# Weighting the experts' second biases on GpSimd instead of multiplying them in on TensorE

## The edit

GpSimd's plan loses the cutting of the parts and gains a piece `c_eb` for each image, behind the ranking of the same image (for image 1 also behind `c_ln3.2`). The biases come in already repeated on all 128 partitions, as 384 numbers per partition of the input pack `last`, where they were 3 numbers per partition of the pack `ffn`. `c_ym0` and `c_ym1` wait for `c_eb` and start from its sum. TensorE's and ScalarE's plans lose `bias_turn` and `bias_put`; all other pieces keep their order.

```diff
 PLAN_POOL
-a_ln.2 bias_cut.0 a_ln2.0 ... c_ln3.0 c_ln3.1 c_rank.0 c_rank.1 c_ln3.2 c_rank.2
+a_ln.2 a_ln2.0 ... c_ln3.0 c_ln3.1 c_rank.0 c_eb.0 c_rank.1 c_ln3.2 c_eb.1 c_rank.2 c_eb.2
...
+            def c_eb(i):
+
+                pool.wait_ge(*at("c_gt", i))
+                if i == 0:
+                    pool.wait_ge(sem("in5"), 16 * len(L5))
+                own.link(g.tensor_tensor(be2_gated[:], gates[:, i % 2].to_broadcast([P, TILES, EXPERTS, C]),
+                                         bass.AP(be2.tensor, be2.offset, [be2.ap[0], [0, TILES], be2.ap[1], be2.ap[2]]), ALU.mult))
+                own.link(g.tensor_tensor(be2_gated[:, :, 0:2], be2_gated[:, :, 0:2], be2_gated[:, :, 2:4], ALU.add))
+                own.link(g.tensor_tensor(be2_gated[:, :, 0], be2_gated[:, :, 0], be2_gated[:, :, 1], ALU.add))
+                g.tensor_tensor(acc[:, i], be2_gated[:, :, 0], x_all[:, i], ALU.add).then_inc(sem("c_eb"), 1)
...
 def c_ym(i, h):
                 dve.wait_ge(*at("c_gt", i))
+                dve.wait_ge(*at("c_eb", i))
...
-                        so_far = acc[:, i, t, :] if done >= TILES else x_all[:, i, t, :]
-                        v.scalar_tensor_tensor(acc[:, i, t, :], ps[:, 2, cols_of(2 * t + e)], gates[...], so_far,
+                        v.scalar_tensor_tensor(acc[:, i, t, :], ps[:, 2, cols_of(2 * t + e)], gates[...], acc[:, i, t, :],
...
 def c_dn(i, k):
                 if k % 3 == 0:
                     banks.take([2], "c_o", i, 2 * TILES * (k // 3 + 1))
-                    if i == 0 and k == 0:
-                        pe.wait_ge(sem("be2_set"), 1)
-                    n = TILES * 2 * C
-                    part = be2p[0:PARTS, 2 * C * (k // 3):2 * C * (k // 3) + 2 * C]
-                    both = bass.AP(part.tensor, part.offset, [part.ap[0], [0, TILES], part.ap[1]])
-                    mm(ps[:, 2, 0:n].rearrange("p (t n) -> p t n", t=TILES), onesb[0:PARTS, :], both, True, False)
...
-                        ins = mm(..., we2[:, e, mt, :], False, k % 3 == 2 and x == 1 and t == TILES - 1)
+                        ins = mm(..., we2[:, e, mt, :], k % 3 == 0 and x == 0 and t == 0, k % 3 == 2 and x == 1 and t == TILES - 1)
```

More of the change, by code:

```diff
@@ L88 @@
 a_qkv.2 a_nm.0 a_stt0.0 a_tk.1 a_stt1.0 a_tq.1 a_pv0.0 a_s0.1 a_s1.1 a_pv1.0 a_osel.0 a_nm.1 a_stt0.1 a_ont.0 a_tk.2 a_proj.0
-a_tq.2 a_stt1.1 a_s0.2 a_x2t.0 bias_turn.0 a_s1.2 a_y1.0 a_pv0.1 a_pv1.1 a_nm.2 a_osel.1 a_stt0.2 a_ont.1 a_stt1.2 a_proj.1
-a_pv0.2 a_pv1.2 a_osel.2 a_ont.2 a_x2t.1 a_proj.2 a_y1.1 a_x2t.2 a_y1.2 gam1.2 w2m.0 w2m.1 w2m.2 gam2.2 yt.0 yt.1 c_xt.0 c_q.0
-yt.2 c_conv.0 c_xt.1 c_tq.0 c_xt.2 c_q.1 c_tt.0 c_offs.0 c_conv.1 c_conv.2 c_tt.1 c_sel0.0 c_offs.1 c_tt.2 c_sel1.0 c_sel2.0
@@ L92 @@
[L92 to L99, removed]
+a_tq.2 a_stt1.1 a_s0.2 a_x2t.0 a_s1.2 a_y1.0 a_pv0.1 a_pv1.1 a_nm.2 a_osel.1 a_stt0.2 a_ont.1 a_stt1.2 a_proj.1 a_pv0.2 a_pv1.2
@@ new lines @@
+a_osel.2 a_ont.2 a_x2t.1 a_proj.2 a_y1.1 a_x2t.2 a_y1.2 gam1.2 w2m.0 w2m.1 w2m.2 gam2.2 yt.0 yt.1 c_xt.0 c_q.0 yt.2 c_conv.0
+c_xt.1 c_tq.0 c_xt.2 c_q.1 c_tt.0 c_offs.0 c_conv.1 c_conv.2 c_tt.1 c_sel0.0 c_offs.1 c_tt.2 c_sel1.0 c_sel2.0 c_offs.2 c_sm.0
+c_sel0.1 c_kv.0 c_sel1.1 c_sel2.1 c_tq.1 c_sel0.2 c_sm.1 c_sel1.2 c_tk.0 c_sel2.2 c_s0.0 c_s1.0 c_kv.1 c_q.2 c_s2.0 c_s3.0
+c_sm.2 c_s4.0 c_tk.1 c_s5.0 c_s0.1 c_s1.1 c_q2.0 c_stt0.0 c_stt1.0 c_stt2.0 c_tq.2 c_stt3.0 c_pv0.0 c_stt4.0 c_stt5.0 c_pv1.0
@@ new lines @@
+c_s2.1 c_s3.1 c_pv2.0 c_s4.1 c_osel.0 c_s5.1 c_kv.2 c_ont.0 c_q2.1 c_proj.0 c_stt0.1 c_stt1.1 c_tk.2 c_stt2.1 c_stt3.1 c_x3t.0
+c_pv0.1 c_stt4.1 c_up0.0 c_stt5.1 c_pv1.1 c_s0.2 c_s1.2 c_pv2.1 c_up1.0 c_gate.0 c_s2.2 c_s3.2 c_up2.0 c_osel.1 c_up3.0 c_s4.2
+c_ont.1 c_up4.0 c_proj.1 c_up5.0 c_s5.2 c_dn0.0 c_dn1.0 c_q2.2 c_x3t.1 c_dn2.0 c_stt0.2 c_stt1.2 c_gate.1 c_up0.1 c_stt2.2
+c_up1.1 c_stt3.2 c_pv0.2 c_stt4.2 c_stt5.2 c_dn3.0 c_pv1.2 c_pv2.2 c_dn4.0 c_osel.2 c_up2.1 c_dn5.0 c_ont.2 c_up3.1 c_proj.2
@@ L100 @@
+c_up4.1 c_dn0.1 c_dn1.1 c_up5.1 c_x3t.2 c_dn2.1 c_gate.2 c_up0.2 c_dn3.1 c_dn4.1 c_dn5.1 c_up1.2 c_up2.2 c_dn0.2 c_up3.2 c_dn1.2
+c_dn2.2 c_up4.2 c_up5.2 c_dn3.2 c_dn4.2 c_dn5.2
 """
@@ L104 @@
 conv_weights.0 a_mid.1 signs_1.0 a_sq.2 a_exp0.0 a_kt.1 a_exp1.0 a_qt.1 a_hi.2 a_ot.0 a_mid.2 a_oc.0 a_kt.2 a_exp0.1 a_qt.2
[L105 to L111, removed]
+a_exp1.1 a_x2c.0 a_y1c.0 a_ot.1 a_oc.1 a_exp0.2 a_exp1.2 a_ot.2 a_oc.2 a_x2c.1 a_y1c.1 a_x2c.2 a_y1c.2 signs_2.0 gelu_table.0
+gelus.2 b_y2.0 b_y2.1 b_y2.2 c_xnt.0 c_xp.0 c_qh.0 c_qm.0 c_xnt.1 c_xp.1 c_qt.0 c_tg.0 c_qh.1 c_th.0 c_xnt.2 c_xp.2 c_qm.1
+c_tg.1 c_hy0.0 c_hy1.0 c_tg.2 c_th.1 c_th.2 c_xsc.0 c_hy0.1 c_hy1.1 c_kh.0 c_km.0 c_qt.1 c_hy0.2 c_hy1.2 c_xsc.1 c_kt.0 c_kh.1
+c_qh.2 c_km.1 c_xsc.2 c_kt.1 c_qm.2 c_exp0.0 c_exp1.0 c_exp2.0 c_exp3.0 c_exp4.0 c_exp5.0 c_qt.2 c_ot.0 c_kh.2 c_km.2 c_oc.0
+c_exp0.1 c_exp1.1 c_kt.2 c_x3c.0 c_exp2.1 c_exp3.1 c_exp4.1 c_exp5.1 c_h0.0 c_ot.1 c_h1.0 c_h2.0 c_h3.0 c_oc.1 c_h4.0 c_h5.0
+c_ge.0 c_x3c.1 c_exp0.2 c_exp1.2 c_exp2.2 c_ge.1 c_exp3.2 c_exp4.2 c_exp5.2 c_h0.1 c_ot.2 c_h1.1 c_oc.2 c_h2.1 c_h3.1 c_h4.1
+c_x3c.2 c_h5.1 c_ge.2 c_h0.2 c_h1.2 c_h2.2 c_h3.2 c_h4.2 c_h5.2
 """
@@ L127 @@
 PLAN_POOL = """
-a_ln.0 a_ln.1 pool_pads.0 a_ln.2 bias_cut.0 a_ln2.0 repad.0 late.0 a_ln2.1 a_ln2.2 c_ln.0 c_xz.0 c_sh.0 repad.1 c_ln.1 c_xz.1
-c_ln.2 c_cr.0 c_sh.1 c_sh.2 c_cr.1 repad.2 c_cr.2 c_xz.2 c_ln3.0 c_ln3.1 c_rank.0 c_rank.1 c_ln3.2 c_rank.2
+a_ln.0 a_ln.1 pool_pads.0 a_ln.2 a_ln2.0 repad.0 late.0 a_ln2.1 a_ln2.2 c_ln.0 c_xz.0 c_sh.0 repad.1 c_ln.1 c_xz.1 c_ln.2 c_cr.0
+c_sh.1 c_sh.2 c_cr.1 repad.2 c_cr.2 c_xz.2 c_ln3.0 c_ln3.1 c_rank.0 c_eb.0 c_rank.1 c_ln3.2 c_eb.1 c_rank.2 c_eb.2
 """
@@ L147 @@
     tables=(("cpb_b1", P, (1,)), ("cpb_w2", P, (HEADS,)), ("flip", WIN, (P,)), ("wproj", P, (C,))),
-    ffn=(("w1", P, (HID,)), ("w2", P, (MT, C)), ("w1s", P, (HID,)), ("b2", P, (1,)), ("be2c", P, (PARTS,))),
+    ffn=(("w1", P, (HID,)), ("w2", P, (MT, C)), ("w1s", P, (HID,)), ("b2", P, (1,))),
     conv=(("wqt", P, (P,)), ("wconv", P, (9, C)), ("wq", P, (C,)), ("lng", P, (1,)), ("lnb", P, (1,))),
     sample=(("wkv", P, (2, C)), ("woffp", P, (2, P)), ("posc", P, (2 * TOK,)), ("spread_of", P, (1 + TILES, P))),
-    last=(("wo", P, (C,)), ("wg", P, (EXPERTS,)), ("tri", P, (TILES * EXPERTS, EXPERTS))),
+    last=(("be2", P, (EXPERTS, C)), ("wo", P, (C,)), ("wg", P, (EXPERTS,)), ("tri", P, (TILES * EXPERTS, EXPERTS))),
     we1=(("we1", P, (EXPERTS, HID)),),
@@ L206, in build_program @@
         table, cpb_w1, cpb_b1, cpb_w2, flip, wproj = view["table"], view["cpb_w1"], view["cpb_b1"], view["cpb_w2"], view["flip"], view["wproj"]
-        w1, w1s, w2, b2, be2c = view["w1"], view["w1s"], view["w2"], view["b2"], view["be2c"]
+        w1, w1s, w2, b2 = view["w1"], view["w1s"], view["w2"], view["b2"]
         wqt, wconv, wq, lng, lnb = view["wqt"], view["wconv"], view["wq"], view["lng"], view["lnb"]
@@ L213, in build_program @@
         identb = sb("identb", [P, P], BF16)
-        be2p = sb("be2p", [P, EXPERTS * C], BF16)
-        be2_rest = sb("be2_rest", [P, PARTS])
-        be2_cut = sb("be2_cut", [P, PARTS, PARTS], BF16)
+        be2 = view["be2"]
+        be2_gated = sb("be2_gated", [P, TILES, EXPERTS, C])
         onesb = sb("onesb", [P, P], BF16)
@@ L552, in c_cr @@
                 roots("cc", i, 1e-3).then_inc(sem("c_crs"), 1)
[L554 to L561, removed]
             def c_ln3(i):
@@ L590, in c_rank @@
                 g.tensor_scalar(gn[:], gn[:], 1e-9, None, ALU.add).then_inc(sem("c_gn"), 1)
-            run(dict(a_ln=a_ln, repad=repad, a_ln2=a_ln2, c_ln=c_ln, c_xz=c_xz, c_sh=c_sh, c_cr=c_cr,
-                     c_ln3=c_ln3, c_rank=c_rank, pool_pads=pool_pads, late=late, bias_cut=bias_cut), PLAN_POOL)
+            def c_eb(i):
[7 more added lines that the diff above has]
+                g.tensor_tensor(acc[:, i], be2_gated[:, :, 0], x_all[:, i], ALU.add).then_inc(sem("c_eb"), 1)
+            run(dict(c_eb=c_eb, a_ln=a_ln, repad=repad, a_ln2=a_ln2, c_ln=c_ln, c_xz=c_xz, c_sh=c_sh, c_cr=c_cr,
+                     c_ln3=c_ln3, c_rank=c_rank, pool_pads=pool_pads, late=late), PLAN_POOL)
         @program.vector
@@ L1010, in c_ym @@
                             dve.wait_ge(*at("c_o", i, done - TILES + 1))
-                        so_far = acc[:, i, t, :] if done >= TILES else x_all[:, i, t, :]
-                        v.scalar_tensor_tensor(acc[:, i, t, :], ps[:, 2, cols_of(2 * t + e)], gates[:, i % 2, t, 2 * h + e:2 * h + e + 1], so_far,
+                        v.scalar_tensor_tensor(acc[:, i, t, :], ps[:, 2, cols_of(2 * t + e)], gates[:, i % 2, t, 2 * h + e:2 * h + e + 1], acc[:, i, t, :],
                                                ALU.mult, ALU.add).then_inc(sem("c_o"), 1)
@@ L1068, in table_2 @@
                         ins.then_inc(sem("tables"), 1)
-            def bias_put(i):
-                act.wait_ge(sem("be2_turned"), 1)
-                a.copy(be2p[0:PARTS, :], psb[0:PARTS, 3, 0:EXPERTS * C]).then_inc(sem("be2_set"), 1)
             def signs_1(i):
```

(8 more changed lines are left out.)

## The program it belongs to

```python
def _L1_ffn_ref(x, gate_w, gate_b, w1, b1, w2, b2):       # 4 experts, top 2, hidden 384
    scores = jnp.einsum('bsd,de->bse', x, gate_w) + gate_b
    probs = jax.nn.softmax(scores, axis=-1)
    ...
    masked = probs * mask                                  # the two highest
    masked = masked / (jnp.sum(masked, axis=-1, keepdims=True) + 1e-09)
    h = jax.nn.gelu(jnp.einsum('bsd,edh->ebsh', x, w1) + b1[:, None, None, :], approximate=False)
    y = jnp.einsum('ebsh,ehd->ebsd', h, w2) + b2[:, None, None, :]
    return jnp.einsum('bse,ebsd->bsd', masked, y)
...
t = t + _L1_ffn_ref(_ln_t(t), ...)
```

## Where the time went without the edit

| what | value |
|---|---|
| time, median of 3 (lowest, highest) | 207.06 us (206.87, 207.43) |
| the profiled execution's own time | 207.86 us |
| span of its slowest core (all cores) | 206.1 us (204.6 to 206.1) |
| mean granted TensorE clock | 0.974 to 0.983 of full speed |
| TensorE matmuls, busy | 174.6 us, 85% of the span |
| VectorE, ScalarE, GpSimd, busy | 116.3, 106.4, 35.5 us |
| chain that ended last, by engine | TensorE 61%, VectorE 20%, ScalarE 6% |

### Its profile

One profiled execution on the slowest core, in us unless ns is written; L12 is line 12 of the kernel. 1 busy time (PEld: TensorE's weight loads), 2 busy tenths in 40 slices (PEclk: granted clock), 3 DMA queues, 4 the chain that ended last, 5 costly groups with the idle time before them and its releaser, 6 DMA issues.

```text
span 206.1 us, 4694 instructions; the slowest of 8 cores (204.6 to 206.1 us)
## 1 busy us (share of the span) xinstructions
PE 174.6 (85%) x1889; PEld 119.6 (58%) x1889; DVE 116.3 (56%) x323; ACT 106.4 (52%) x181; POOL 35.5 (17%) x119
## 2 busy tenths in 40 slices
PE   8709979789967597888998998688679999999993
PEld 2305556566645273778975655434435785788883
DVE  4375898746264726641668759946814982144211
ACT  2404997556332750345054653677398448836330
POOL 4500300018011001540310000000010042070400
PEclk9975999999999999999999999999999999999998
DMA  5748600000000000000000000000000000000000
GB/s 104 206 178 117 231 2 3 3 0 3 3 5 0 0 3 0 2 0 3 0 0 3 0 0 3 0 3 0 0 3 2 3 2 0 3 19 0 22 0 19
DMA packets 3185, 4.87 MB, mean 24 GB/s; under 512 B 1230, under 2 KB 2524, under 8 KB 3164
## 3 DMA queue, kind: packets, MB, share of 16 engines
q1 hardware_dynamic: 2876, 4.31, 8.0%
q10 hardware_dynamic: 288, 0.27, 0.5%
HBM read 4.27 MB, written 0.31 MB: 22 GB/s over the span
## 4 chain that ended last, share of the span: by engine, by line
PE 61%; DVE 20%; ACT 6%; issue 5%; DMA 4%; POOL 2%; SPq 1%; DVEq 0%
PE ps L1329 50%; DVE nmax_c L928 6%; PE ps L1421 5%; DMA keep<-in_keep 4%; PE ps L1343 3%; PE ps L1338 2%; ACT prob L1277 2%; DVE wprod L919 2%; DVE stacks_t L960 1%; DVE nmax_a L751 1%; ACT stacks_t L1134 1%; POOL rstd_a L499 1%; ACT stacks_t L1139 1%; SPq L419 1%; DVE prob L722 1%
## 5 line engine op out<-in xcount | busy, mean ns | idle before, releaser
L928 DVE TENSOR_REDUCE nmax_c<-ps 128x4 f32<-128x1024 f32 x18 | 21.4, 1219 | 10.7 <-PE ps L1329 10.6
L1329 PE MATMUL ps<-stacks_t 64*64 64x64 bf16 (+1 forms) x432 | 17.4, 222 | 4.9 <-DVE nmax_c L928 1.5
L1277 ACT ACTIVATE prob<-ps 128x1024 f32<-128x1024 f32 x18 | 17.6, 1031 | 5.5 <-PE ps L1329 5.3
L1338 PE MATMUL ps<-onesb 128*128 128x512 bf16 x53 | 15.0, 413 | 5.2 <-DVE wsum L659 3.6
L1329 PE MATMUL ps<-turned_x,we 128*128 128x256 f32 x72 | 18.9, 390 | 0.0
L1329 PEld LDWEIGHTS ps<-stacks_t 64*64 64x64 bf16 (+1 forms) x432 | 8.1, 103 | 18.5 <-issue 8.6
L1329 PE MATMUL ps<-we,hidden 128*128 128x96 f32 x144 | 18.3, 278 | 0.0
L1329 PEld LDWEIGHTS ps<-we,hidden 128*128 128x128 f32 x144 | 17.1, 191 | 1.6 <-issue 1.5
L1421 PE MATMUL ps<-identb,stacks 128*128 128x128 bf16 x216 | 15.6, 224 | 2.6 <-ACT stacks_t L1134 1.3
L1421 PEld LDWEIGHTS ps<-identb,stacks 128*128 128x128 bf16 x216 | 13.2, 101 | 5.7 <-issue 2.7
L1307 ACT ACTIVATE hidden<-ps 128x512 f32<-128x512 f32 x18 | 10.8, 599 | 10.3 <-PE ps L1329 10.3
(11 more groups left out here) (248 smaller groups left out, 321.7 us busy)
## 6 DMA issues: line engine op xcount, KB each, us to landing
we<-in_we SPq DMA_DIRECT2D x1, 768.0 KB, 6.1
sample<-in_sample SPq DMA_DIRECT2D x1, 672.0 KB, 8.0
we<-in_we SPq DMA_DIRECT2D x1, 576.0 KB, 7.0
conv<-in_conv SPq DMA_DIRECT2D x1, 545.0 KB, 6.9
hidden<-in_ffn SPq DMA_DIRECT2D x1, 530.0 KB, 6.1
hy<-bt_scratch SPq DMA_DIRECT2D x8, 42.4 KB
x_all<-in_x SPq DMA_DIRECT2D x3, 96.0 KB, 2.8
out<-u_hid SPq DMA_DIRECT2D x3, 96.0 KB, 1.6
```

The costliest lines, as they stand in the source:

```text
L928: v.tensor_reduce(dst, src, AX.X, ALU.max, negate=True).then_inc(sem("c_mx"), 1)
L1277: a.activation(prob[:, k % 4, :], flat(4 + 2 * (k % 2), 1024), ACT.Exp, scale=float(HD) ** -0.5).then_inc(sem("c_exp"), 1)
L1329: return m.matmul(o, l, r, start=start, stop=stop)
L1338: m.matmul(ps[:, bank, :].rearrange("p (r n) -> p r n", n=P), onesb[:], every, start=True, stop=True)
```

## Expected

TensorE was taken as the bound from 160 us to the end. Waits for GpSimd's pass cost 4.2 us, less 0.5 and 0.2 us won back, so 3.5 us slower: 210.5 us, between 207.7 and 213.0 us.

## Timing with the edit

The kernel now needs 3.9% more time.

The changed kernel took 215.60 us (median of 4, 215.06 to 215.87), the kernel before 207.25 us (median of 4, 206.87 to 207.76). The ratio is 1.0388, with a 95% interval of 1.0368 to 1.0408 (the two medians alone give 1.0403): slower by 8.35 us. The forecast was 210.5 us, 207.7 to 213.0 us; the time lies above it.

A forecast was written before the change was run, and what follows sets the result against it.

The forecast's parts named there:

- What bounds the stretch, and what the removal is worth: TensorE bounds from 160 us to the end; removing six bias matmuls of 0.26 us there saves about 1.6 us.
- The 0.2 to 0.3 us for the three early transposes of the bias parts: On TensorE near 48 us, removing the parts' three transposes saves at most 0.3 us; the sum took 0.2 us.
- The length of GpSimd's pass: Four GpSimd operations per image, at 2 ns an element over a 187 ns base: 3.8 us, 4 us with gaps.
- The waits in the first two images: VectorE's wait for the pass returns TensorE's bank late: 2.2 us lost in the first image, 4.2 us in all after the second.
- The third image: Its bank comes back about when TensorE asks for it; only its two bias matmuls, 0.5 us, are won back.
- The step that failed: Behind the waits on TensorE, matmuls were shifted by the wait with durations kept: 4.2 us lost, nothing for the clock.
- The forecast sum of 3.5 us: Whole kernel slower by 4.2 us of waits less 0.5 us (third image's bias matmuls) less 0.2 us (transposes).
- The other side of the forecast: GpSimd's pass under 1.3 us, every bank back before TensorE asks: faster, 205.3 us, 1.8 us saved; chance of faster 0.08.

## Looking back

### Why the forecast had the right side and too small a size

**The main cause.** The changed kernel is 8.35 us slower because VectorE may not add any expert before GpSimd's sum of weighted biases is there. That holds PSUM bank 2 back from TensorE, which stands idle for 2.62 and 2.64 us where it had had no wait, and TensorE's granted clock falls behind both idle times, which makes the matmuls there 4.7 us longer on the slowest core. The six bias matmuls that were taken away give 1.6 us back. With the same pass on GpSimd and no wait for it (second biases left out) the kernel took 205.73 us, against 215.60 us with the wait; the kernel before, run beside it, took 207.38 us. With the waits kept and TensorE given matmuls of ones to do in them, whose results nobody reads, it took 211.75 us.

**What bounds the stretch, and what the removal is worth: right.** TensorE was said to be the bound from 160 us to the end, and each bias matmul to cost 0.26 us there. Without pass, wait and bias matmuls the kernel took 205.65 us, 1.7 us under before, with an interval of 1.0 to 2.4 us; six times 0.26 us is 1.56 us.

**The 0.2 to 0.3 us for the three early transposes of the bias parts: not won where they stood.** Before, near 48 us, TensorE took 1.30 us from the start of the score matmuls ahead of them to the start of those behind them; without them 1.31 us, as it now waits 0.21 us there for ScalarE. They had filled a wait.

**The length of GpSimd's pass: right within 0.2 us, though its largest operation was not.** It was put at 3.8 us, or 4 us with the gaps, from operations of 8 and 32 elements, and measured 3.88 us with the gaps. The 384-element operation took 0.99 us where the estimate gives 0.96, and the 192-element ones 0.59 where it gives 0.57. The 768-element one took 1.47 us where it gives 1.72, and that is why the whole came out a little shorter. From 192 to 384 elements the slope is 2.1 ns for an element ((993 - 591) / 192). The Trainium skill, "GPSIMD Engine Reference", section "Elementwise — side-by-side cycle accounting", states about 2.6 cycles for an element with two inputs, at the 1.2 GHz of its section "Specifications": 2.2 ns, an estimate from that page, and the trace agrees for these sums; the product of 768 elements, at 1.9 ns for an element over all, lies below it.

**The waits in the first two images: right.** The forecast had TensorE lose 2.2 us to the first wait for the pass and another 2.0 us to the second, each net of the bias matmuls. Measured are 2.62 and 2.64 us idle; less two bias matmuls of 0.26 us ahead of each, that is 2.1 us each.

**The third image: right in kind, a little short.** The third image's PSUM bank was forecast to come back about when TensorE asks for it. In the changed kernel it came earlier than asked, because TensorE was late by its slow matmuls; with the two waits filled by matmuls of ones, and so the clock held up, TensorE waited 0.32 us.

**The step that failed** is the one that shifted every matmul by the length of the wait and kept its duration. The sum held 4.2 us for the two waits, less the bias matmuls of the third image and the transposes, and put the clock behind the waits at nothing without a reason: an idle time was charged by its length alone. In this kernel that leaves out almost half of its price: on the slowest core 5.3 us of idle time brought 4.7 us of longer matmuls with it. Behind the second wait the granted clock stood at 0.50, 1.2 GHz, for the whole of 24 down-projection matmuls, which took 5.43 us where they had taken 2.92 us at 2.4 GHz. That the idle time is the cause is shown by the kernel whose waits were filled with matmuls of ones: the 24 matmuls took 2.92 us again, and 3.85 us came back. The forecast sum of 3.5 us is close to the 4.4 us by which that kernel is over the time before, and the step from there to 215.6 us is what the falling clock puts on top. The Trainium skill, "TensorE: Matmul & The Clock Gate", section "What's actually happening", says that the default state of the clock is throttled and that activity releases the throttle; the trace agrees, with 1.00 while TensorE was kept busy and 0.50 behind the idle times.

**The other side of the forecast**, a pass under 1.3 us that is done before anybody asks, which would have made the kernel faster, did not come; the pass was three times as long.

### What to carry to other kernels

When work moves from a saturated engine to an idle one, look first at who waits for its result and how much slack that wait has: here the pass of image 0 began at 171.99 us and TensorE came for the bank that hung on it at 174.45 us; with 1.0 us of multiply-adds in between that left under 1.5 us for a pass of 3.9 us. Price an idle time of TensorE in a dense stretch by its length and by the matmuls behind it at the lower clock, from rows of the same kernel; here the second part was 3.2 to 4.7 us, by core, on top of 5.3 us. Work on GpSimd that nobody waits for cost nothing that the runs show (205.73 us with it, 205.65 us without), so a sum that is needed only at the end of a chain may be better added there than taken as its start; that order was not run.

### What the runs showed of the hardware that had not been expected

- Idle times of TensorE of the same length did not cost the same. In the changed kernel each of the eight cores waited 2.62 to 2.65 us twice. Behind the first wait the matmuls were longer by 1.6 us on four cores and by 2.9 to 3.1 us on the other four; behind the second by 1.5 us on six cores and by 3.0 to 3.1 us on two, one of them the slowest core, where 24 matmuls took 5.43 us in place of 2.92. No core paid the higher price twice, and the two prices together were 3.2 to 4.7 us. So neither the length of the wait nor its place sets the price alone; what does was not tried.
- Nor did the clock fall at the same point: the first eight matmuls behind the first wait took 2.02 us at a granted clock of 0.50 on one core, and 1.13 us at 1.00 on another, where it fell only behind them.
- A short idle time cost its length alone: with the two waits filled TensorE waited once behind 165 us, for 0.31 to 0.35 us on the eight cores, and on each of them the 24 matmuls behind it took 2.92 us, their duration at 2.4 GHz.
- GpSimd's product of 768 elements, both of whose inputs are read repeatedly (each gate for 96 channels, the biases for two tiles), took 1.47 us, 1.9 ns for an element over all; the sum of 384 elements, with nothing repeated, took 0.99 us, 2.6 ns for an element. Whether the repetition, the multiplication or the length makes it cheaper was not separated.
